# Owner numbers after the row load, and batch 1's norm and picks one tile later, in a decoder layer with routed experts

### What is the reference?

```python
x = _layernorm(x + _L0_xattn_ref(...))             # x2 in the kernel, (2, 512, 128)
probs = softmax(xf @ Wr + br)                      # 8 experts
topw, topi = top_k(probs, 2); topw = topw / sum(topw)
h = gelu(xf @ Wi_e + bi_e) * sigmoid(xf @ Wg_e + bg_e)   # 512 wide
r = xf + (h @ Wo_e + bo_e)
y_e = (r - mu) * rsqrt(var + EPS) * g_e + b_e
out = einsum('te,eth->th', c, y)                   # c holds topw at topi
x = _layernorm(x + out)
```

### Which lines change?

Four things change. GpSimd waits for the second piece of batch 0's rows before it scatters that batch's owner numbers. Batch 1's owner numbers are scattered after tiles 7, 9, 11 and 13 instead of 6, 7, 8 and 9. The turning of batch 1's second norm (`x2`) on TensorE, and its copy on ScalarE, move from step 1 to step 2 of the loop over tiles. Batch 1's logits, picks, slots and tile map move from tiles 2, 3 and 4, 5 and 6 to 3, 4 and 5, 6 and 7.

```diff
-LOGITS_TILE, PICK_TILES, SLOTS_TILE, TILE_MAP_TILE = 2, (3, 4), 5, 6
-SCATTER_AFTER, OWN_AFTER = 3, (3, 4, 5, 6)
+X2T_TILE, LOGITS_TILE, PICK_TILES, SLOTS_TILE, TILE_MAP_TILE = 2, 3, (4, 5), 6, 7
+SCATTER_AFTER, OWN_AFTER = 3, (4, 6, 8, 10)
...
                 if n:
                     copy_hidden(n - 1)
-                if n == 1:
+                if n == X2T_TILE:
                     copy_x2T(1)
...
             for t in range(QT):
                 scatter(0, t)
+            pool.wait_ge(rows_loaded[0][1], 16)
             for t in range(QT):
                 own(0, t)
...
                 if 1 <= n <= TILES:
                     turn_hidden(n - 1)
-                if n == 1:
+                if n == X2T_TILE:
                     turn_x2(1)
                 if n >= 2:
                     down(n - 2)
```

### What did one profiled run look like?

One profiled execution on the slowest core, in us unless ns is written; L12 is line 12 of the kernel. 1 busy time (PEld: TensorE's weight loads), 2 busy tenths in 40 slices (PEclk: granted clock), 3 DMA queues, 4 the chain that ended last, 5 costly groups with the idle time before them and its releaser, 6 DMA issues.

```text
span 451.3 us, 9426 instructions
## 1 busy us (share of the span) xinstructions
PE 405.1 (90%) x3520; PEld 311.2 (69%) x3520; DVE 305.9 (68%) x794; ACT 219.9 (49%) x423; POOL 137.9 (31%) x202
## 2 busy tenths in 40 slices
PE   6798999999999989999999899995899999999920
PEld 3565666666666667656999677995677888788720
DVE  7489888878788786744767365631578556557936
ACT  3732775766656657356122364231574555555500
POOL 8100424464456252100000000670013775222240
PEclk9899999999999999999999999998998999999985
DMA  5881153221011000300011120298000131200020
GB/s 151 251 257 36 54 124 120 60 89 39 26 28 39 12 2 2 106 1 1 0 34 61 46 79 17 89 180 145 4 7 25 63 88 5 56 14 9 16 76 23
DMA packets 40619, 27.51 MB, mean 61 GB/s; under 512 B 10754, under 2 KB 37487, under 8 KB 40576
## 3 DMA queue, kind: packets, MB, share of 16 engines
q1 hardware_dynamic: 38032, 24.39, 20.7%
q0 software_dynamic: 1984, 2.13, 1.5%
q10 hardware_dynamic: 560, 0.40, 0.4%
HBM read 17.94 MB, written 9.75 MB: 61 GB/s over the span
## 4 chain that ended last, share of the span: by engine, by line
PE 69%; DVE 17%; DMA 5%; ACT 4%; issue 3%; SPq 1%; POOLq 0%; POOL 0%; DVEq 0%; ACTq 0%
PE bank L1553 8%; DVE neg_max L1057 8%; PE duo L1505 7%; PE bank L1538 5%; PE bank L1896 4%; PE bank L1792 4%; PE duo L1865 4%; PE duo L1792 3%; DMA first_rows<-slots 3%; PE bank L1865 3%; PE duo L1709 3%; PE duo L1509 2%; PE duo L1655 2%; PE duo L1878 2%; PE bank L1470 2%
## 5 line engine op out<-in xcount | busy, mean ns | idle before, releaser
L677 ACT ACTIVATE probs<-bank 128x512 f32<-128x512 f32 x160 | 87.7, 599 | 47.6 <-PE bank L1538 46.7
L1057 DVE TENSOR_REDUCE neg_max<-duo 128x2 f32<-128x1024 f32 (+2 forms) x96 | 96.6, 1036 | 12.7 <-PE duo L1509 12.5
L869 POOL TENSOR_SCALAR_AFFINE_SELECT probs<-probs 128x512 f32<-128x512 f32 x64 | 40.6, 638 | 97.9 <-ACT probs L677 97.8
L902 POOL DMA_INDIRECT results<-z,owner x30 | 30.5, 1015 | 79.7 <-DVE z L1286 76.6
L889 POOL DMA_INDIRECT slots<-x_both,slots_i x16 | 16.6, 1040 | 105.2 <-DVE slots_i L1244 100.6
L1553 PE MATMUL bank<-probs,v_now 128*32 128x128 f32 (+2 forms) x896 | 41.3, 322 | 0.0
L1271 DVE SCALAR_TENSOR_TENSOR hidden<-gate,gelu 128x512 f32<-128x512 f32 x30 | 20.7, 692 | 24.4 <-ACT gate L755 24.2
L1153 DVE TENSOR_REDUCE xneg<-duo 128x3 f32<-128x462 f32 (+1 forms) x48 | 26.8, 581 | 13.9 <-PE duo L1657 13.6
L1553 PEld LDWEIGHTS bank<-probs,v_now 128*32 128x32 f32 x896 | 23.8, 109 | 12.2 <-issue 6.2
L1896 PE MATMUL bank<-wo_all,hidden_T 128*128 x240 | 32.1, 277 | 0.0
L1865 PE MATMUL duo<-w_all,rows_T 128*128 x90 | 30.8, 471 | 0.0
(11 more groups left out here) (259 smaller groups left out, 864.3 us busy)
## 6 DMA issues: line engine op xcount, KB each, us to landing
v_all<-in_Wig SPq DMA_DIRECT2D x16, 256.0 KB, 2.9
stacks<-scratch SPq DMA_DIRECT2D x16, 128.0 KB, 2.2
wo_all<-in_Wo_e SPq DMA_DIRECT2D x4, 512.0 KB, 11.7
slots<-x SPq DMA_DIRECT2D x2, 960.0 KB, 5.0
scratch<-early SPq DMA_DIRECT2D x6, 256.0 KB, 3.6
gathered<-results SPq DMA_DIRECT2D x4, 260.0 KB, 3.3
scratch<-x SPq DMA_DIRECT2D x4, 256.0 KB, 2.4
x_both<-scratch SPq DMA_DIRECT2D x32, 32.0 KB, 1.8
```

The costliest lines, as they stand in the source:

```text
L677: nc.scalar.activation(to, source, ACT.Exp).then_inc(S["exp_done"], 1)
L869: nc.gpsimd.affine_select(out=blocks, in_=blocks, compare_op=ALU.is_ge, fill=0.0, base=0, pattern=[[0, QT], [1, P]], channel_multiplier=-1 ...
L902: nc.gpsimd.indirect_dma_start(results[b], bass.IndirectOffsetOnAxis(owner[:, b, t:t + 1], 0), z[:, n % Z_RING, :], None, bounds_check=2 * ...
L1057: nc.vector.tensor_reduce(neg_max[:, s % 2, heads[0]:heads[-1] + 1, qt], source, AX.X, ALU.max, negate=True).then_inc(S["slot_free"], 1)
```

### How long did it take before?

| | before |
|---|---|
| median of 3 runs | 454.35 us (453.15 to 455.64) |
| profiled execution, its own time | 453.06 us |
| its span | 451.3 us |
| busy: TensorE, VectorE, ScalarE, GpSimd | 90%, 68%, 49%, 31% |
| chain that ended last | TensorE 69%, VectorE 17%, DMA 5%, ScalarE 4% |

### Faster or slower?

New time over old: 0.9854, so faster.

The changed kernel took 447.62 us (median of 4 runs, 447.09 to 448.15) beside 454.87 us of the kernel before (4 runs, 453.15 to 455.64): a ratio of 0.9854, 95% interval 0.983 to 0.9878, so 7.2 us faster where 448.4 us was forecast. The two profiled executions took 448.15 and 453.06 us, 4.9 us apart; their spans, 446.4 and 451.3 us, show the same 4.9. (All lines of the changed kernel's program behind GpSimd's new wait have numbers higher by one.)

The account below looks back on a forecast made before the run. TensorE was taken to set the pace in the expert stage's first tiles, its waits running without slack to the end. 3.5 + 1.8 = 5.3 us plus a little for the clock: 454.35 - 5.9 = 448.4 us, range 445.8 to 452.3.

Parts of the forecast that it names:

- 3.5 us for the rows: First tiles of the expert stage: of TensorE's 4.2 us wait for batch 0's rows, 3.5 us come back.
- 0.6 us for the clock behind them: TensorE's clock was to sag less after a shorter stop; the prediction called this gain "a little".
- 1.8 us for the x2 turning: Up-projection of tile 2 goes ahead of TensorE's 2.0 us wait for batch 1's normalised x2, saving about 1.8 us.
- the bad case: Owner scatters starting near 310 us delay first stores to near 334, hold four z buffers, cost about 3.4 us over.
- The owner scatters slow the row load: Batch 0's first 192 KB takes 14.3 us beside eight owner scatters; behind the rows, it lands some 7 us sooner.
- TensorE then waits for ScalarE's copies: TensorE's wait for the rows ended at 313.8 us; the copies it waits for instead end at 310.3.
- The picks' wait: Picks keep their distances to each other, so TensorE's wait for them moves along and stays; no gain claimed.
- Spreading batch 1's owner numbers: Takes work off a GpSimd queue that is behind, but VectorE's waits for it do not reach TensorE.

### Why was the prediction right?

It forecast 448.4 us and the kernel took 447.62. The main cause of the 7.2 us is TensorE's stop for batch 0's rows, which the owner scatters had drawn out: with the wait that puts those scatters behind the rows as the only change, the kernel took 448.86 us, 5.7 of the 7.2 us.

That the total came so close is in part luck. The forecast added 3.5 us for the rows with 0.6 us for the clock behind them, and 1.8 us for the x2 turning. In the profiled executions the first two gave 4.6 us together and the turning 0.9, so one term too small and one too large nearly made up for each other. The 7.2 us of the medians hold more of the clock than either (below). The price of the bad case was given as near 457.5 us; 454.35 + 3.4 is 457.75.

- *The owner scatters slow the row load, which lands some 7 us sooner without them.* Right. The first 192 KB landed in 6.4 instead of 14.3 us, and with half of the scatters back beside it in 10.3 us, so each of the eight costs about 1 us (0.7 us in the trace of a kernel in which only the tile numbers were later: there the piece took 11.9 us beside all eight). The Wo loads ahead on the queue are the second cause: with the rows put ahead of Wo and all scatters left where they were, the piece landed in 7.9 us and TensorE's stop was gone as well. The engines' share of busy time hid this: 1.17 against 1.10 from 300 to 305 us, at 99 against 287 GB/s. By the Trainium skill, DMA: Bandwidth & Descriptors, Specifications, transfers under 512 bytes are short of line rate because the engine reads, modifies and writes; the drop from 287 to 99 GB/s with 4-byte rows in flight agrees, though no run here shows the mechanism. The Trainium skill, DMA: Bandwidth & Descriptors, Queues, rings and completion order, says that each DMA engine takes turns between its queues packet by packet, which would let one queue's small writes slow another queue's big loads; the 14.3 against 6.4 us agrees, and again no run shows the mechanism.
- *TensorE then waits for ScalarE's copies, and 3.5 us come back.* Right in kind. The projection started 3.7 us sooner, behind a wait of 0.6 us for those copies. What was under-sized is what the stop did afterwards: the 16 projection matmuls behind it took 3.26 us in stretches with a granted clock of 0.84 and 0.82, and 2.05 us at 1.00 without the stop. To the first up-projection it was 4.6 us, where the prediction had 3.5 and 0.6, its "a little" for the clock.
- *Turning x2 a tile later saves 1.8 of the 2.0 us.* Over-sized: the trace shows 0.9, the 2.0 us wait less a new one of 1.1 us. Putting that turning alone back cost 1.3 us by the medians (448.92 against 447.62 us) and 0.6 against each set's own runs of the kernel before. The up-projection of tile 2 does come ahead of the wait, as foreseen. What the prediction left out is what stands behind it: VectorE's norm did not move, and TensorE may turn the rows of tile 4 only when VectorE has computed the low part of tile 3's, which it does after the norm. From the changed kernel's timeline:

```profile
318.75 1.13 DVE L965 TENSOR_SCALAR x_both<-x_both,small 128x128 f32<-128x128 f32 x4
...
319.80 0.68 DVE L1272 SCALAR_TENSOR_TENSOR hidden<-gate,gelu 128x512 f32<-128x512 f32 x1
320.40 0.28 DVE L1264 TENSOR_TENSOR rows_T<-duo,rows_T 128x128 fp32r<-128x128 f32 x1
...
320.82 0.30 PE L1847 MATMUL duo<-columns,first_rows 128*128 128x128 f32 x1 [1.10 <-DVE rows_T L1264]
```

  The norm, the gating and the low rows follow each other on VectorE without a gap, and TensorE stands 1.1 us for the last of them. The 2.0 us were not the price of a badly placed wait alone; about half were VectorE's own work, which TensorE waits for in another place instead.
- *The picks' wait moves along and stays.* Right: 1.9 us before and after.
- *Spreading batch 1's owner numbers does not reach TensorE.* Right: with the old places back, VectorE waited 4.1 us for stored results, TensorE had no such wait, and the kernel took 445.89 us (447.46 us in the run with the changed kernel's clock), so it was no slower.
- *Against it: late owner numbers hold the ring of z buffers.* The start near 310 us came true (309.48), the price did not. The prediction took the 10.0 us that a scatter needed to land (median over both batches) when batch 0's ran beside the loads; with those behind the loads the median was 5.1 us, the first store went out at 327.84 instead of the feared 334 us, and VectorE never waited for the ring.

Between the two profiled executions the gain is 4.9 us, between the medians 7.2, and the mean granted clock of the runs tells most of the difference. The profiled execution of the kernel before was granted 0.972 over its span and took 453.06 us. Of 20 more runs of that kernel, timed beside the experiments, three had 0.972 and took 452.61 to 453.37 us; the other 17 had 0.960 to 0.968 and took 453.5 to 457.4 us. All four runs of the changed kernel had 0.971 to 0.974. So at like clock the change is worth about 5 us, and the rest goes with the lower clock that the kernel before was granted in most of its runs. That its longer stops are the reason for that clock is not shown.

What stays open: with the new tile numbers and the later x2 turning alone, the kernel gained 2.8 us by the medians, 1.1 by the profiled spans and about 2 at like clock, where the shorter wait gives 0.9. So the two parts alone add up to 8.5 us beside 7.2 together.

### What carries over to other kernels?

Put scatters of a few bytes each where no load that an engine waits for is in flight: here eight of them, 4 bytes a row, drew a 192 KB load out from 6.4 to 14.3 us. A busy share of the DMA engines that stays near 1 while the GB/s fall, as from 287 to 99 here, is the sign to look for. A load on the critical path can also go ahead of a larger one on its queue that is needed later; here either cure was enough, since TensorE had to wait for ScalarE's copies until 310 to 311 us anyway. Before a wait is hidden by moving its consumer, look at what else waits for the same producer: here half of the stop came back at the next turning of rows.

### What was not expected of the hardware?

The clock behind a short stop of TensorE differs from one execution to the next; 1.00 in these rows is the upper of its two levels, 2.4 GHz, and a lower number says that part of the stretch ran at 1.2 GHz. After the same stop of 2.0 us for x2 it was granted 0.66 from 320 to 325 us in the kernel that only waits with batch 0's owner numbers, and 1.00 in the changed kernel with x2 turned in step 1 again; after the same 1.9 us for the picks it was 0.74 from 340 to 345 us in the changed kernel and 1.00 in the changed kernel with batch 1's owner numbers scattered every tile again, where the tiles up to number 8 took 1.2 us less (34.45 against 35.62 us from the start of the last cross-attention turning to the up-projection of tile 8). Of these 1.2 us, 1.0 come between the up-projections of tiles 6 and 8, around and behind that stop, and from tile 8 to the last down-projection the two took the same 81.6 us. So two executions of nearly the same program differ here by about a microsecond in the one stretch where their clocks differ.
